# First attention: a quarter of each group's moves issued by ScalarE, the last group turned by TensorE, the first pair's loads issued during the first normalisation

## What was changed

ScalarE issues the moves of the fourth source quarter (`ACT_QUADS = (3,)`), four of the 16 of each group, at the first step of the next group; SyncE issues the other twelve. The last group isn't moved: its other three rows are turned by TensorE as its first one was, and copied by ScalarE. The weights and bias tables of the first pair are allocated outside and issued by SyncE in the first normalisation, the weights before the bias row's store and the tables behind it. The bias row's matmuls read the one-hot rows from four partition groups, and ScalarE instead of VectorE copies them out, after its first two square roots. The exponential's table is loaded at the start of the attention's block.

```diff
     def sync(self, sp):
+        S, a = self.S, self.a
         for b in range(BATCH):
-            sp.dma_start(self.S.X[:, b * TPB:(b + 1) * TPB, :],
-                         self.x[b, :, :].rearrange("(i p) d -> p i d", p=P)).then_inc(self.got_x[b], 16)
-        sp.dma_start(self.onehot[:, :], self.bucket_onehot).then_inc(self.got_emb, 16)
-        sp.dma_start(self.emb[:, :], self.rel_emb).then_inc(self.got_emb, 16)
-        sp.wait_ge(self.vec_copied, 4)
-        sp.dma_start(self.S.bias_vec, self.bias_row[:, :]).then_inc(self.vec_stored, 16)
+            sp.dma_start(S.X[:, b * TPB:(b + 1) * TPB, :],
+                         a["L0_attn_x"][b, :, :].rearrange("(i p) d -> p i d", p=P)).then_inc(self.got_x[b], 16)
+        sp.dma_start(self.onehot[:, :], a["bucket_onehot"]).then_inc(self.got_emb, 16)
+        for c in range(self.CHUNKS):
+            sp.dma_start(self.emb[c * BUCKETS:(c + 1) * BUCKETS, :], a["L0_attn_rel_emb"]).then_inc(self.got_emb, 16)
+        S.load_weights(sp, 0)
+        sp.wait_ge(self.vec_copied, self.CHUNKS)
+        sp.dma_start(S.bias_vec, self.bias_row[:, :]).then_inc(self.vec_stored, 16)
         sp.wait_ge(self.vec_stored, 16)
-
+        S.load_tables(sp, 0)
...
     def tensor(self, pe):
-        pe.wait_ge(self.got_emb, 32)
-        for c in range(4):
-            pe.matmul(self.bias_ps[:, c, :], self.emb[:, :], self.onehot[:, c * BANK:(c + 1) * BANK],
+        pe.wait_ge(self.got_emb, 16 + 16 * self.CHUNKS)
+        for c in range(self.CHUNKS):
+            rows = slice(c * BUCKETS, (c + 1) * BUCKETS)
+            pe.matmul(self.bias_ps[:, c, :], self.emb[rows, :], self.onehot[rows, :],
                       start=True, stop=True).then_inc(self.vec_ready, 1)
         pe.wait_ge(self.ident_ready, 1)
-
     def before_group(self, dve, g):
         dve.wait_ge(self.got_x[4 * g // TPB], 16)
-
-    def vector(self, dve):
-        for c in range(4):
-            dve.wait_ge(self.vec_ready, c + 1)
-            dve.tensor_copy(self.bias_row[:, c * BANK:(c + 1) * BANK], self.bias_ps[:, c, :]).then_inc(self.vec_copied, 1)
+    def after_root(self, act, g):
+        if g < 2:
+            for c in range(2 * g, 2 * g + 2):
+                act.wait_ge(self.vec_ready, c + 1)
+                act.activation(self.bias_row[:, c * BANK:(c + 1) * BANK], self.bias_ps[:, c, :],
+                               ACT.Copy).then_inc(self.vec_copied, 1)
...
+                other.after_root(act, g)
...
-    FLAT_ROWS = 3
+    TURN_EVERY = 2
+    FIRST_FLAT = 1
+    ACT_QUADS = (3,)
...
+    MOVED = GROUPS - 1
+    def by_pe(m, h):
+        return m >= PER_GROUP * MOVED or (m % TURN_EVERY == 0 and h == 0)
+    def place(m, h):
+        return 2 * h + m % PER_GROUP
+    ROWS = [(m, h) for m in range(STEPS) for h in range(2)]
+    PE_ROW = {row: n for n, row in enumerate(row for row in ROWS if by_pe(*row))}
+    FLAT_ROW = {row: n for n, row in enumerate(row for row in ROWS if not by_pe(*row))}
...
+        def move(queue, G, quads):
+            flat_rows = [row for row in FLAT_ROW if row[0] // PER_GROUP == G]
+            queue.wait_ge(flat_turned, max(FLAT_ROW[row] for row in flat_rows) + 1)
+            if G >= GROUP_RING:
+                queue.wait_ge(pv_done, G - GROUP_RING + 1)
+            lo, hi = min(place(*row) for row in flat_rows), max(place(*row) for row in flat_rows) + 1
+            for src in quads:
+                for dst in range(QUADS):
+                    queue.dma_start(probsT[dst * BLOCK:(dst + 1) * BLOCK, G % GROUP_RING, src, lo:hi, :],
+                                    flat[src * BLOCK:(src + 1) * BLOCK, G % FLAT_RING, dst, lo - FIRST_FLAT:hi - FIRST_FLAT, :]
+                                    ).then_inc(moved[G % 2], 16)
         @block.sync
         def _(sp):
-            def move(G):
-                sp.wait_ge(flat_turned, FLAT_ROWS * (G + 1))
-                if G >= GROUP_RING:
-                    sp.wait_ge(pv_done, G - GROUP_RING + 1)
-                for src in range(QUADS):
-                    for dst in range(QUADS):
-                        sp.dma_start(probsT[dst * BLOCK:(dst + 1) * BLOCK, G % GROUP_RING, src, 1:4, :],
-                                     flat[src * BLOCK:(src + 1) * BLOCK, G % FLAT_RING, dst, :, :]).then_inc(moved[G % 2], 16)
-            load(sp, 0)
             sp.dma_start(bo_rows[:, :], bo.partition_broadcast(P)).then_inc(bo_in, 16)
             sp.dma_start(wo[:, :, :], Wo.rearrange("(a p) n -> p a n", p=P)).then_inc(S.wo_in, 16)
-            load(sp, 1)
+            S.load_weights(sp, 1)
+            S.load_tables(sp, 1)
             sp.dma_start(S.gateT[:, :], gate_w.rearrange("e d -> d e"),
                          allow_slow_non_contiguous=True).then_inc(S.gate_in, 16)
-            for G in range(GROUPS):
-                move(G)
+            for G in range(MOVED):
+                move(sp, G, [src for src in range(QUADS) if src not in ACT_QUADS])
...
+            def turn_probs(m, h):
+                pe.wait_ge(probs_scaled, 2 * m + h + 1)
+                if PE_ROW[m, h] > 0:
+                    pe.wait_ge(turned_copied, PE_ROW[m, h])
...
+                    last_step = PER_GROUP * G + PER_GROUP - 1
+                    pe.wait_ge(turned_copied, max(PE_ROW[row] for row in PE_ROW if row[0] <= last_step) + 1)
+                    if G < MOVED:
+                        pe.wait_ge(moved[G % 2], 256 * (G // 2 + 1))
...
                 if pv_steps(m) is not None:
                     pv(*pv_steps(m))
+                if by_pe(m, 1):
+                    turn_probs(m, 1)
...
+            act.preload_act_table_set("exp_and_others")
...
-                if m % PER_GROUP == 0:
-                    copy_turned(m)
+                if m % PER_GROUP == 0 and 0 < m // PER_GROUP <= MOVED:
+                    move(act, m // PER_GROUP - 1, ACT_QUADS)
+                if by_pe(m, 0):
+                    copy_turned(m, 0)
...
+                if by_pe(m, 1):
+                    copy_turned(m, 1)
                 if pv_steps(m) is not None and pv_steps(m)[1] == 1 and pv_steps(m)[0] % 2 == 1:
                     store_half(pv_steps(m)[0] // 2)
...
+        def load_weights(queue, pair):
+            for n, (w, lo) in enumerate(((Wq, 0), (Wkv, 0), (Wkv, L0_HEADS * DH))):
+                queue.dma_start(S.w_qkv[:, pair % 2, n, :],
+                                w[:, lo + pair * P:lo + (pair + 1) * P]).then_inc(S.weights_in[pair % 2], 16)
+
+        def load_tables(queue, pair):
+            for h in range(2):
+                queue.dma_start(S.table[:, pair % 2, h, :],
+                                toeplitz_rows(S.bias_vec, 2 * pair + h)).then_inc(S.tables_in[pair % 2], 16)
+        S.load_weights, S.load_tables = load_weights, load_tables
+        with nc.sbuf_tensor("XN0", [P, TILES, DIM], FP32) as S.XN:
+            normalize(nc, S, "ln0", chunks(S.XT), beside=lambda stack: Constants(nc, S, stack, a))
+        bias_attention(nc, S, Wq, Wkv, a["L0_attn_Wo"], a["L0_attn_bo"], a["L0_ffn_gate_w"])
```

More of the change, by code:

```diff
@@ L55, in before_group @@
         pass
+    def after_root(self, act, g):
+        pass
     def vector(self, dve):
@@ L60, with __init__ @@
 class Constants(Beside):
-    def __init__(self, nc, S, held, x, rel_emb, bucket_onehot):
-        self.S, self.x, self.rel_emb, self.bucket_onehot = S, x, rel_emb, bucket_onehot
+    CHUNKS = 4
+    def __init__(self, nc, S, held, a):
+        self.S, self.a = S, a
         sem = nc.alloc_semaphore
@@ L66, in __init__ @@
         self.vec_ready, self.vec_copied, self.vec_stored = sem("bias_row_ready"), sem("bias_row_copied"), sem("bias_row_stored")
-        self.emb = held.enter_context(nc.sbuf_tensor("emb", [BUCKETS, L0_HEADS], FP32))
-        self.onehot = held.enter_context(nc.sbuf_tensor("onehot", [BUCKETS, 2 * SEQ], FP32))
+        self.emb = held.enter_context(nc.sbuf_tensor("emb", [self.CHUNKS * BUCKETS, L0_HEADS], FP32))
+        self.onehot = held.enter_context(nc.sbuf_tensor("onehot", [self.CHUNKS * BUCKETS, BANK], FP32))
         self.bias_row = held.enter_context(nc.sbuf_tensor("bias_row", [L0_HEADS, 2 * SEQ], FP32))
@@ L196, in bias_attention @@
     sem = nc.alloc_semaphore
-    weights_in, tables_in = [sem(f"w_in{i}") for i in range(2)], [sem(f"table_in{i}") for i in range(2)]
+    weights_in, tables_in, W, table = S.weights_in, S.tables_in, S.w_qkv, S.table
     projected, proj_copied = sem("projected"), sem("proj_copied")
@@ L205, in bias_attention @@
     bo_in, bo_added = sem("bo_in"), sem("bo_added")
-    def flat_rows(m, h):
-        return FLAT_ROWS * (m // 2) + (h if m % 2 == 0 else 1 + h + 1)
+    MOVED = GROUPS - 1
[6 more added lines that the diff above has]
+    FLAT_ROW = {row: n for n, row in enumerate(row for row in ROWS if not by_pe(*row))}
     with ExitStack() as held:
-        W = held.enter_context(nc.sbuf_tensor("w_qkv", [P, 2, 3, P], FP32))
-        table = held.enter_context(nc.sbuf_tensor("bias_table", [P, 2, 2, TABLE_W], FP32))
```

(47 more changed lines are left out.)

## The computation

```python
def _L0_attn_ref(x, Wq, Wkv, Wo, bo, rel_emb):
    ...
    dots = jnp.einsum('bhid,bhjd->bhij', q, k) * scale
    dots = dots + _rel_bias(rel_emb, n)[None]
    attn = jax.nn.softmax(dots, axis=-1)
    out = jnp.einsum('bhij,bhjd->bhid', attn, v)
    out = out.transpose(0, 2, 1, 3).reshape(b, n, h * d)
    return out @ Wo + bo
...
x = x + _L0_attn_ref(_layernorm(x, axis=-1), L0_attn_Wq, L0_attn_Wkv, L0_attn_Wo, L0_attn_bo, L0_attn_rel_emb)
x = x + _L0_ffn_ref(_layernorm(x, axis=-1), L0_ffn_gate_w, L0_ffn_w1, L0_ffn_w2, L0_ffn_w3)
x = x + _L1_attn_ref(_layernorm(x, axis=-1), ...)
x = x + _L1_ffn_ref(_layernorm(x, axis=-1), L1_ffn_w_gate, L1_ffn_w_up, L1_ffn_w_down)
```

## Baseline

| what | value |
|---|---|
| time, median of 3 runs | 1325.66 us (1324.43 to 1326.78) |
| profiled execution | 1325.75 us, span 1323.9 us |
| TensorE busy | 1171.0 us, 88% of the span |
| VectorE busy | 964.3 us, 73% |
| ScalarE busy | 650.6 us, 49% |
| GpSimd busy | 600.9 us, 45% |
| first score matmul, last product with v | 30.7 us, 739.3 us |
| 16 products with v, half a group, in the steady state | 1.95 us |
| moves `probsT<-flat` | 1024 issues of 96.0 KB by SyncE, 2.2 us from issue to landing |
| exponentials (ScalarE) | 256, 293.6 us busy, 258.6 us idle before them for VectorE's maxima |

### One profiled run, no edit

How to read it: one execution, slowest core, us unless ns; L and a number is a source line. 1 busy time by engine, 2 the same in 40 slices (tenths; PEclk the granted TensorE clock), 3 DMA queues, 4 the chain that set the end, 5 groups by cost and what they waited for, 6 DMA issues and landing times. The chain is left out here.

```text
span 1323.9 us, 20879 instructions
## 1 busy us (share of the span) xinstructions
PE 1171.0 (88%) x7014; PEld 704.6 (53%) x7014; DVE 964.3 (73%) x2117; ACT 650.6 (49%) x1294; POOL 600.9 (45%) x349
## 2 busy tenths in 40 slices
PE   6799999999999999999997599999589998786475
PEld 2345555555555555555454456666456666665344
DVE  3788788888888788887885354444557778856996
ACT  2666566666666566656653122222257777222221
POOL 1776676777677676766774000000033453201243
PEclk9999999999999999999998689999679999896697
DMA  5466676766767667676656100000100000100000
GB/s 152 119 145 151 175 183 159 185 171 174 184 158 185 165 173 185 158 182 177 151 145 152 48 13 12 25 12 13 33 19 2 1 3 1 50 33 0 0 8 24
DMA packets 80698, 129.93 MB, mean 98 GB/s; under 512 B 23350, under 2 KB 46486, under 8 KB 80550
## 3 DMA queue, kind: packets, MB, share of 16 engines
q1 hardware_dynamic: 69366, 115.69, 34.1%
q10 hardware_dynamic: 11232, 12.98, 4.0%
HBM read 26.70 MB, written 1.23 MB: 21 GB/s over the span
## 5 line engine op out<-in xcount | busy, mean ns | idle before, releaser
L443 POOL TENSOR_TENSOR probs<-probs,row_inv 128x1024 f32<-128x1024 f32 x256 | 479.5, 1894 | 201.1 <-DVE row_inv L397 201.1
L451 ACT ACTIVATE probs<-probs,neg_max 128x1024 f32<-128x1024 f32 x256 | 293.6, 1148 | 258.6 <-DVE neg_max L393 258.6
L393 DVE CUSTOM_DVE_ANT_0 probs<-scores,bias_table 128x1024 f32<-128x1024 f32 x256 | 300.9, 1210 | 27.3 <-PE scores L283 26.3
L283 PE MATMUL scores<-kT,qT 64*128 64x512 f32 x1024 | 256.1, 619 | 15.7 <-DVE neg_max L393 15.4
L349 PE MATMUL out_ps<-probsT,v 128*64 128x256 f32 x2048 | 252.4, 389 | 15.3 <-issue 8.2
L403 DVE STREAM_TRANSPOSE flat<-probs 128x1024 f32<-128x1024 f32 x192 | 234.0, 1230 | 18.9 <-DMA probsT<-flat 12.2
L349 PEld LDWEIGHTS out_ps<-probsT,v 128*64 128x64 f32 x2048 | 139.3, 138 | 165.0 <-issue 84.1
L283 PEld LDWEIGHTS scores<-kT,qT 64*128 64x128 f32 x1024 | 88.7, 187 | 133.6 <-issue 71.0
L561 PE MATMUL hidden_ps<-XT,w 128*128 128x512 f32 x256 | 118.4, 606 | 0.5 <-DVE hidden L631 0.5
L756 POOL TENSOR_TENSOR l_probs_n<-l_probs,l_inv 128x1024 f32<-128x1024 f32 x32 | 60.6, 1894 | 104.5 <-DVE l_inv L882 104.5
L593 ACT ACTIVATE silu<-hidden_ps 128x512 f32<-128x512 f32 x64 | 38.2, 597 | 128.9 <-PE hidden_ps L561 128.9
(11 more groups left out here) (269 smaller groups left out, 1497.7 us busy)
## 6 DMA issues: line engine op xcount, KB each, us to landing
probsT<-flat SPq DMA_DIRECT2D x1024, 96.0 KB, 2.2
bias_table<-bias_vec ACTq DMA_DIRECT2D x60, 192.0 KB, 3.5
bias_table<-bias_vec SPq DMA_DIRECT2D x4, 960.0 KB, 8.1
w<-in_L_ffn_w SPq DMA_DIRECT2D x16, 128.0 KB, 2.1
X<-in_L_attn_x SPq DMA_DIRECT2D x2, 512.0 KB, 5.5
w2s<-in_L_ffn_w SPq DMA_DIRECT2D x8, 128.0 KB, 2.2
slotT<-rank_dram SPq DMA_DIRECT2D x2, 512.0 KB
out<-X SPq DMA_DIRECT2D x4, 256.0 KB, 2.3
```

The lines of the kernel that those rows point to most:

```text
L283: last = pe.matmul(scores[:, h, half * BANK:(half + 1) * BANK], qT[h * DH:(h + 1) * DH, b, t * P:(t + 1) * P], kT[h * DH:(h + 1) * DH, b, ...
L393: dve.tensor_tensor_reduce(probs[:, m % RING, h, :], scores[:, h, :], table[:, parity, h, t * P:t * P + SEQ], -1.0, 3e38, ALU.add, ALU.min ...
L443: pool.tensor_tensor(probs[:, m % RING, h, :], probs[:, m % RING, h, :], inv[:, m % RING, h:h + 1].broadcast_to([P, SEQ]), ALU.mult).then_ ...
L451: act.activation(probs[:, m % RING, h, :], probs[:, m % RING, h, :], ACT.Exp, bias=neg_max[:, m % RING, h:h + 1], scale=-1.0, accum_out=su ...
```

## On the chip

The edit saved 0.96% of the run time.

The changed kernel takes 1313.34 us, median of 4 runs (1310.20 to 1315.69), against 1325.30 us (1324.43 to 1326.78, 4 runs) for the kernel before. The ratio is 0.9904 with a 95% interval of 0.9878 to 0.9929, so the change is faster by 0.7 to 1.2%. The prediction was 1314.5 us with a range of 1307 to 1322 us. The profiled execution of the changed kernel is its slowest, 1315.69 us, span 1313.6 us.

What follows compares the result with a forecast made beforehand. The prediction took TensorE to bound the first attention, with SyncE's queue level with it. From 1325.7 us it subtracted 2 (loop), 7.5 (end) and 1.7 (start) to forecast 1314.5 us, range 1307 to 1322 in 8 of 10 cases.

Steps and rivals of the forecast that it cites:

- That TensorE paces the steady state: First attention's steady state: TensorE is the limit, busy 148.42 of 150 us, with SyncE's queue of moves only level with it.
- 2 us gained in the steady state: First attention's loop: taking a quarter of the moves off SyncE ends small idle times of TensorE, 2 us gained.
- 7.5 us at the end: Attention's end: the last group needs no move, its last products begin near 724 and end near 731.8, 7.5 us earlier.
- 1.7 us at the start: First projection: weights land earlier, ending a 3.86 us wait, but ScalarE's copies delay the normalisation; 1.7 us gained.
- The feared other side: Attention's 63 groups: ScalarE's issues delay maxima, TensorE waits 0.3 us a group, 19 us lost, 1333 us; slower given 0.06.

## Review

### Why the prediction was nearly right, and which of its terms were off

**The main cause** of the 12.0 us is the attention's end. In the kernel before, SyncE issues 16 moves a group at about 0.67 us each with its waits, 10.7 us, with a median gap of only 0.10 us between groups. VectorE had turned the last row at 717.50 us; SyncE was still issuing the second last group's moves, began those of the last group 4.5 us later, at 722.00 us, and ended them at 732.3 us. TensorE stood 5.27 and 4.84 us and ran the last 64 products in 10.9 us. In the changed kernel it doesn't wait for a move there, and the products take 7.13 us; the stretch from the last group's first turn to the last product fell from 29.41 to 20.85 us. With the old start kept, the new attention took 1315.45 us against 1324.13 us before, ratio 0.9945 (0.9926 to 0.9963).

The parts of the attention in one profiled execution of each kernel, in us. A turn is the first row of a group that TensorE turns; the time is the median of the kernel's runs; the kernel before took 1325.30 us beside the changed kernel, 1324.47 us beside the last row's.

| kernel | first scores at | first to tenth turn | tenth to last turn | last turn to last product | time |
|---|---|---|---|---|---|
| before | 30.7 | 95.6 | 576.7 | 29.4 | 1324.13 |
| new start alone | 25.8 | 94.5 | 575.9 | 30.6 | 1320.25 |
| new start, last group turned by TensorE | 25.3 | 93.2 | 578.2 | 23.5 | 1312.29 |
| new start, ScalarE's share of the issues | 25.6 | 98.1 | 573.1 | 22.6 | 1312.82 |
| the changed kernel, all three | 26.2 | 100.2 | 573.6 | 20.9 | 1313.34 |
| old start, ScalarE's share, last group turned | 30.6 | 96.0 | 573.0 | 22.5 | 1315.45 |
| all three, bias row's matmuls on one group of partitions | 26.7 | 98.1 | 571.1 | 20.8 | 1312.35 |

**That TensorE paces the steady state** held for the median group, which takes 10.59 us in both kernels, whether SyncE's queue rests 0.10 or 2.69 us between groups. It did not hold for every group: in the kernel before, products with v waited three times for moves that landed late, 3.4 us in all. The argument for it had a weak step: that SyncE issues without a break was read from a merged row, and the changed kernel has the same kind of row, 756 issues in 670.15 us, although its queue rests. The queue of the kernel before is in fact full, but only the single issues show it.

**2 us gained in the steady state** failed as a term of the sum, but not because nothing happened. From the tenth to the last group's first turn the four kernels with ScalarE's share take 571.1 to 573.6 us and the three without it 575.9 to 578.2 us, 4.2 us more in the mean. From the first to the tenth turn it is the other way round, 96.0 to 100.2 us with the share and 93.2 to 95.6 without, 3.7 us in the mean. The split at the tenth turn was chosen after the traces were seen, and there is one execution of each kernel. What the prediction left out is the loss: the waits for moves end, but TensorE waits for ScalarE's copies of the projections, 5.9 us between 60 and 700 us in the changed kernel, where there was no such wait before. With SyncE issuing all moves again and the last group still turned by TensorE, the kernel took 1312.29 us, inside the changed kernel's 1310.20 to 1315.69. The net term is zero within what the runs can tell.

**7.5 us at the end** was nearly right: 8.56 us in the profiles. The order of copies, turns, products and store was forecast, and the last products began 13.7 us after the last group's first turn where 14.1 had been forecast; 64 products took 7.13 instead of 7.8 us. What the prediction got wrong is to whom the gain belongs. It gave ScalarE's share no part of the end and the turned last group the whole. All with the new start, the kernel took 1312.82 us with the last group moved as before and only ScalarE's share kept, 1312.29 us with only the turned last group kept, and 1320.25 us with neither. The two halves are substitutes. Fewer issues by SyncE let its queue be up to date when the last rows are ready: with ScalarE's share alone SyncE began the last group's moves 0.3 us after VectorE had turned the last row and ended them 8.0 us after it, where it had been 4.5 and 14.8 us in the kernel before. And a last group that isn't moved makes the backlog harmless. A sum that gives each half its own gain would have counted it twice.

DMA: Bandwidth & Descriptors, a page of the Trainium skill, says under "Issuing engines are not separate DMA queues" that issuing from several engines only saves the sequencer's time, which is usually small beside the transfer. The first half agrees with this trace, where the DMA share stays 0.68; the second holds for one move, 0.59 us to issue and 2.4 us to land, but sixteen of them a group filled the queue.

**1.7 us at the start** was mis-sized: the first scores came 4.48 us earlier, and with the new start as the only change the kernel took 1320.25 us against 1324.13 us, ratio 0.9969 (0.9957 to 0.9980), about 3.9 us. The step that failed is that ScalarE's copies of the bias row, by delaying the normalisation, would eat more than half of the 3.86 us waited for the weights. In the changed kernel TensorE waits 0.94 us ahead of the first projection, and the normalisation's last matmul ends not later but 1.8 us earlier, at 17.3 instead of 19.1 us, because the eight matmuls of the bias row take 1.90 instead of 7.00 us. With these matmuls put back on one group of partitions the delay came: the normalisation's last matmul ended at 20.3 us, and the first projection began 1.7 us earlier than in the kernel before, the size forecast, for which the prediction gives no working. But then the projections took 3.67 instead of 6.02 us, the first scores came 4.1 us earlier than in the kernel before, and the kernel took 1312.35 us. So the early weights with ScalarE's copies bring the start's gain with either kind of matmuls.

**The feared other side** was that ScalarE's issues make the row maxima late and hold TensorE back by 19 us. Those waits did not grow, they fell: between 60 and 700 us TensorE waited 4.7 us for the maxima in the changed kernel and 8.2 us in the kernel before. What ScalarE's issues hold back are its copies of the projections: 5.9 us of waits, one of them ahead of 3.4 us at half clock.

The sum came out close, 1314.5 against 1313.34 us, partly by luck, because errors cancelled: 2 us too much in the loop, 1.1 us too little at the end, 2 to 3 us too little at the start, and in the profiled execution, the slowest of four, some of the start's gain lost again in the loop.

### What to carry to other kernels

A queue that is just level with the engine that paces the loop costs little inside the loop, here some 4 us in 54 groups, and its whole backlog at the end: look at when the queue issues the last iteration's transfers, not at its share of the loop. When two parts of a change remove the same backlog, expect the gain once; take back each alone and both together to see it. DMA issues placed in a compute engine's own stream delay the copies behind them: here that took back in the first groups what the freed queue gave in the later ones.

### What was not expected of the hardware

The eight matmuls of 32 x 512 took 7.00 us when all read the same 32 partitions and 1.90 us when they read four groups of 32, 3.7 times as fast. TensorE: Matmul & The Clock Gate, a page of the Trainium skill, gives 3.07 for four tiles of K = 32 and N = 512 under "Why this matters for your kernels"; this trace agrees in kind and shows more.

The gain of these 5.1 us didn't reach the time: with the matmuls back on one group of partitions the kernel took 1312.35 us. Behind the quick matmuls the first projections took 6.29 us, behind the slow ones 3.67 us. Weight loads of the first projections, two from the changed kernel and then one from the kernel with the slow matmuls:

```profile
22.64 0.34 PEld L312 LDWEIGHTS scores<-XT,w_qkv 128*128 128x128 f32 x1 [0.52 <-issue]
...
23.93 0.19 PEld L320 LDWEIGHTS turned<-w_qkv,XT 128*128 128x128 f32 x1 [0.24 <-issue]
```
```profile
21.77 0.19 PEld L310 LDWEIGHTS scores<-XT,w_qkv 128*128 128x128 f32 x1 [0.24 <-issue]
```

The difference is that between the half clock, 1.2 GHz, and the full one, 2.4 GHz, as far as durations tell: later, where the granted clock is 0.50 at 129.3 to 132.7 us, weight loads of the scores take 0.35 us, and 0.19 us where it is 1.00. In the stretches of the first projections the profile's clock column says 1.00 in both kernels. But the trace holds no entry on the clock before 23.5 us in the changed kernel and before 20.1 us in the other, and there the column says 1.00 for want of an entry; the loads become short at just these times. So the clock is inferred here from the durations. Ahead of the projections TensorE had been busy for 10.81 of 13.00 us (8 to 21 us) in the kernel with the slow matmuls and for 6.68 of 10.00 us (8 to 18 us) in the changed one. In the kernel before, which had the slow matmuls and then stood 3.86 us waiting for weights, the projections took 6.02 us. In the three other kernels with the quick matmuls they took 5.24 to 5.78 us.

Weight loads that ScalarE issued right behind its four moves took longer to issue: nine of twelve 0.50 to 0.51 us in the changed kernel, where those not behind moves took 0.34 us, and the first of the twelve took 2.28 us. In the three other kernels with ScalarE's share the first took 2.31, 2.20 and 0.67 us. Why the first is so long at times stays open.
